# A two-layer graph attention kernel: the closing order, the score row's spread and the score products changed

## The edit

Five things are changed. (1) The score products of a batch go out as four matmuls per weight, each over two token tiles (256 columns) and each into its own 32 partitions of PSUM, instead of two over 512 columns each into the same eight partitions; so the copy out of PSUM is 128x256 instead of 8x1024, the rows are turned by two 128x128 transposes instead of eight of 8x128, and the f2 rows are stored by four DMAs instead of one. (2) `GAP` is 8 instead of 6. (3) The exponential and the ELU of the last pair before the closing units are issued later. (4) The score row of the last batch is spread in two parts, tiles 0 to 5 ahead of the last projection and 6 and 7 behind it; the scores of the last quarter are copied on VectorE before, not after, ScalarE's copy of the values. (5) The tables for the FFN beside the last batch (`BESIDE_LAST`) and for the quarters (`QUARTERS`) have other numbers.

```diff
             def scores(to):
-                for c in range(2):
-                    last = product(to[0:NF, c * 512:(c + 1) * 512].rearrange("p (t n) -> p t n", n=P),
-                                   [(w[:, k, HF:HF + NF], h[:, k, c * half:(c + 1) * half, :]) for k in range(KF) for h, w in three])
-                return last
+                pairs = [(w[:, k, HF:HF + NF], h[:, k, :, :]) for k in range(KF) for h, w in three]
+                for i, (w, h) in enumerate(pairs):
+                    for q in range(4):
+                        last = nc.tensor.matmul(to[32 * q:32 * q + NF, 0:2 * P].rearrange("p (t n) -> p t n", n=P), w, h[:, 2 * q:2 * q + 2, :],
+                                                start=i == 0, stop=i == len(pairs) - 1)
+                return last

             def scores_T(to, rows):
-                for t in range(T):
-                    last = nc.tensor.transpose(to[:, t * NF:(t + 1) * NF], rows[:, t * P:(t + 1) * P], ident[0:NF, 0:NF])
+                for c in range(2):
+                    last = nc.tensor.transpose(to[:, c * P:(c + 1) * P], rows[:, c * P:(c + 1) * P], ident[:, :])
                 return last
+
+        def first_scores(turned, to):
+            return (to[:, :, :].rearrange("p (q c) h -> p c q h", c=2),
+                    turned[:, 0:2 * P].rearrange("p (c q r) -> p c q r", c=2, r=32)[:, :, :, 0:H])
...
-                    sp.dma_start(f2_rows[0:1, :, :].rearrange("b h n -> (b h) n"), rows0[H:2 * H, :]).then_inc(f2_saved, DMA)
-                    sp.wait_ge(f2_saved, DMA)
+                    for q in range(4):
+                        sp.dma_start(f2_rows[0:1, :, q * 2 * P:(q + 1) * 2 * P].rearrange("b h n -> (b h) n"), rows0[32 * q + H:32 * q + 2 * H, :]).then_inc(f2_saved, DMA)
+                    sp.wait_ge(f2_saved, 4 * DMA)
...
-                    nc.scalar.activation(rows0[:, :], psB[0:2 * H, :], ACT.Copy, scale=sc[0:2 * H, S_F:S_F + 1]).then_inc(rows_done, 1)
+                    nc.scalar.activation(rows0[:, :], psB[:, 0:2 * P], ACT.Copy, scale=scale(S_F)).then_inc(rows_done, 1)
...
-        GAP = 6
+        GAP = 8
...
-        BESIDE_LAST = dict(ff1_0=-1, hidden_0=1, ff2_0=1, y_0=5, gain_0=7, rstd_0=12, rescale_0=13, add_0=14,
-                           ff1_1=7, hidden_1=8, ff2_1=10, y_1=13, rstd_1=14, gain_1=14, rescale_1=15, add_1=16, save_f2o=-22, load_f2o=-16)
+        BESIDE_LAST = dict(ff1_0=-1, hidden_0=4, ff2_0=8, y_0=7, gain_0=8, rstd_0=10, rescale_0=16, add_0=14, ff1_1=9, hidden_1=8, ff2_1=9,
+                      y_1=11, rstd_1=14, gain_1=15, rescale_1=16, add_1=14, save_f2o=-21, load_f2o=-20)
-        QUARTERS = dict(ff1=(-3, -1, 1, 3), hidden=(-2, 0, 2, 4), ff2=(-1, 1, 3, 4), y=(0, 2, 4, 5), turn=(1, 3, 5, 6),
-                        norm=(2, 4, 5, 6), rstd=(2, 4, 5, 6), rescale=(3, 5, 6, 7))
-        SPREAD_F2 = first2[B - 1] + GAP - 7
+        QUARTERS = dict(ff1=(-4, -2, 2, 2), hidden=(-3, -2, 2, 6), ff2=(1, 1, 4, 4), y=(1, 2, 4, 5), turn=(1, 1, 6, 8), norm=(2, 3, 5, 5),
+                      rstd=(2, 4, 4, 9), rescale=(3, 5, 7, 7))
+        SPREAD_F2 = first2[B - 2] + U2 - 1
+        LATE_ELU_EXP, LATE_ELU = K - U2 + 6, K - U2 + 7
+        def last_of_row(j):
+            return j is not None and 2 * j == K - U2 - 2
...
                     j = pair_at(n - ELU_EXP + (0 if layer == 1 else 2))
-                    if j is not None and kinds[2 * j][0] == layer:
+                    if j is not None and kinds[2 * j][0] == layer and not last_of_row(j):
                         elu_exp(j)
+                if n == LATE_ELU_EXP:
+                    elu_exp((K - U2) // 2 - 1)
...
             def valo_low(j):
-                dve.wait_ge(valohi_done, 4 * b + q + 1)
+                if b == B - 1 and q == T // 2 - 1:
+                    dve.wait_ge(proj_done, count1(j) + 1)
+                else:
+                    dve.wait_ge(valohi_done, 4 * b + q + 1)
                 nc.vector.tensor_scalar(f12o[b % 2][:, 2 * q:2 * q + 2, :], both[:, :, F:V], scale(S_FO), None, ALU.mult).then_inc(f12o_done, 1)
+                if b == B - 1 and q == T // 2 - 1:
+                    dve.wait_ge(valohi_done, 4 * b + q + 1)
...
-            def spread_f2():
-                pe.wait_ge(f12o_done, 4 * B)
-                for t in range(T):
+            def spread_f2(q0, q1):
+                pe.wait_ge(f12o_done, 4 * (B - 1) + q1)
+                pe.wait_ge(elu_done, first2[B - 2] // 2 if q1 > 2 else first2[B - 2] // 2 - 1)
+                for t in range(2 * q0, 2 * q1):
                     last = nc.tensor.matmul(psC[:, t * P:(t + 1) * P], f12o[(B - 1) % 2][:, t, 1:2].to_broadcast([P, P]), ident[:, :], start=True, stop=True)
                 last.then_inc(f2_spread, 1)
...
+                if n == SPREAD_F2:
+                    spread_f2(0, 3)
                 j = pair_at(n - PROJECT)
                 if j is not None and kinds[2 * j][0] == 1:
                     project(j)
                 if n == SPREAD_F2:
-                    spread_f2()
+                    spread_f2(3, 4)
```

More of the change, by code:

```diff
@@ L187, in build @@
             wao = sb("wao", [P, KH, 2], F32, tmp)
-            rows0 = sb("rows0", [2 * H, N], F32, tmp)
+            rows0 = sb("rows0", [P, 2 * P], F32, tmp)
             sq = sb("sq", [P, KF * HF], BF16, tmp)
@@ L536, in _ @@
                     dve.wait_ge(f10_ps, 1)
-                    nc.vector.tensor_copy(f1h[0][:, :, :], psD[:, 0:T * NF].rearrange("p (t c) -> p t c", t=T)[:, :, 0:H]).then_inc(f1_done, 1)
+                    nc.vector.tensor_copy(*first_scores(psD, f1h[0])).then_inc(f1_done, 1)
                     split_low(wof[:, :, :], wo_hi[:, :, 0:F], wo_lo[:, :, 0:F], S_WO, 3)
@@ L618, in build @@
         yy = sb("yy", [P, T // 2, F], F32)
-        rows = yy[0:2 * H, :, :].rearrange("c t f -> c (t f)")
+        rows = yy[:, 0, :]
         fin = sb("fin", [P, 3, N], F32)
@@ L695, in build @@
                       turn_h0_0=-38, turn_h0_1=-34, m0=-31, m1=-30, m2=-29, m3=-28, mj_high0=-31, mj_high1=-29, mj_high2=-28, mj_high3=-27,
-                      mj_low0=-30, mj_low1=-29, mj_low2=-28, mj_low3=-25, x1_00=-24, x1_01=-23, x1_10=-22, x1_11=-22, x1_out0=-22, x1_out1=-20,
-                      save_x1=-21, x1_stats0=-22, x1_stats1=-17, x1_rstd=-16, x1_norm0=-15, hv_high0=-15, hv_low0=-14, x1_norm1=-14, hv_high1=-14,
-                      hv_low1=-14, turn0=-14, turn1=-14, rows=-11, rows_out=-11, f1T=-8, f1_out=-5, save_f2=-8, load_cat=-7)
+                      mj_low0=-30, mj_low1=-29, mj_low2=-28, mj_low3=-25, x1_00=-24, x1_01=-23, x1_10=-22, x1_11=-22, x1_out0=-22,
@@ L699, in build @@
+                      x1_out1=-20, save_x1=-21, x1_stats0=-22, x1_stats1=-17, x1_rstd=-16, x1_norm0=-15, hv_high0=-15, hv_low0=-14,
+                      x1_norm1=-14, hv_high1=-14, hv_low1=-14, turn0=-14, turn1=-14, rows=-11, rows_out=-11, f1T=-8, f1_out=-5, save_f2=-8,
+                      load_cat=-7)
         SECOND = dict(load_x=-45, x_stats0=-32, x_stats1=-32, x_rstd=-31, x_norm0=-30, h0_high0=-29, h0_low0=-29, h0_high1=-28, h0_low1=-28,
                       turn_h0_0=-28, turn_h0_1=-27, m0=-26, m1=-25, m2=-24, m3=-21, mj_high0=-26, mj_high1=-24, mj_high2=-23, mj_high3=-21,
-                      mj_low0=-25, mj_low1=-24, mj_low2=-23, mj_low3=-21, x1_00=-21, x1_01=-20, x1_10=-17, x1_11=-17, x1_out0=-18, x1_out1=-17,
@@ L702, in build @@
[L702 to L705, removed]
@@ L706, in build @@
-        BESIDE_LAST = dict(ff1_0=-1, hidden_0=1, ff2_0=1, y_0=5, gain_0=7, rstd_0=12, rescale_0=13, add_0=14,
-                           ff1_1=7, hidden_1=8, ff2_1=10, y_1=13, rstd_1=14, gain_1=14, rescale_1=15, add_1=16, save_f2o=-22, load_f2o=-16)
-        QUARTERS = dict(ff1=(-3, -1, 1, 3), hidden=(-2, 0, 2, 4), ff2=(-1, 1, 3, 4), y=(0, 2, 4, 5), turn=(1, 3, 5, 6),
-                        norm=(2, 4, 5, 6), rstd=(2, 4, 5, 6), rescale=(3, 5, 6, 7))
-        SPREAD_F2 = first2[B - 1] + GAP - 7
+                      mj_low0=-25, mj_low1=-24, mj_low2=-23, mj_low3=-21, x1_00=-21, x1_01=-20, x1_10=-17, x1_11=-17, x1_out0=-18,
@@ new lines, in build @@
+                      x1_out1=-17, save_x1=-18, x1_stats0=-17, x1_stats1=-17, x1_rstd=-17, x1_norm0=-15, hv_high0=-15, hv_low0=-13,
+                      x1_norm1=-13, hv_high1=-13, hv_low1=-12, turn0=-13, turn1=-12, rows=-9, rows_out=-9, f1T=-7, f1_out=-6, save_f2=-9,
+                      load_cat=-7)
+        CLOSING = dict(ff1_0=-1, hidden_0=1, ff2_0=2, y_0=4, rstd_0=5, gain_0=6, rescale_0=7, add_0=8, ff1_1=4, hidden_1=5, ff2_1=6, y_1=9,
+                      rstd_1=10, gain_1=11, rescale_1=12, add_1=13, save_f2o=-22, load_f2o=-16)
@@ L794, in save_f2 @@
                 sp.wait_ge(rows_done, s + 1)
-                sp.dma_start(f2_rows[s:s + 1, :, :].rearrange("b h n -> (b h) n"), rows[H:2 * H, :]).then_inc(f2_saved, DMA)
+                for q in range(4):
```

(17 more changed lines are left out.)

## The computation

```python
h = relu(layernorm(x)); x = x + L0(h)              # graph sum over neighbours
h = relu(layernorm(x))
def gat_heads(x, adj, W, a):                       # 4 heads, then 1 head
    Wh = einsum('bnf,hfo->bhno', x, W)
    f1 = einsum('bhno,ho->bhn', Wh, a[:, :O])      # score of the row
    f2 = einsum('bhno,ho->bhn', Wh, a[:, O:])      # score of the column
    e = f1[:, :, :, None] + f2[:, :, None, :]
    e = where(e > 0, e, 0.01 * e)
    e = where(adj > 0, e, -1e9)
    return einsum('bhnm,bhmo->bhno', softmax(e), Wh)
h = elu(gat_heads(h, adj, W_heads, a_heads))
out = elu(gat_heads(concat(h), adj, W_out, a_out))
y = relu(out @ w1 + b1) @ w2 + b2 + out
x = x + layernorm(y) * gamma + beta
```

## Baseline

| what | value |
|---|---|
| median of 3 runs | 1714.47 us (1713.57 to 1715.9) |
| profiled execution, its own time | 1714.55 us |
| span of the profile | 1712.8 us |
| TensorE (PE) busy | 1583.2 us, 92% |
| VectorE (DVE) busy | 1456.0 us, 85% |
| ScalarE (ACT) busy | 1381.9 us, 81% |
| GpSimd (POOL) busy | 1007.2 us, 59% |
| the 12 score matmuls of the last batch, in the timeline | 1410.06 us to 1412.81 us |
| granted TensorE clock, in 40 slices, tenths | 9769999999999999999999999999999999999998 |

### Its profile

The page is one execution under the profiler, slowest core; times in us unless marked ns, Lnnn a source line. Parts: engine busy times, 40 slices in busy tenths (PEclk is TensorE's granted clock), DMA queues, the critical chain, the costliest instruction groups (busy, mean ns, idle before and its releaser), DMA issues.

```text
span 1712.8 us, 36230 instructions
## 1 busy us (share of the span) xinstructions
PE 1583.2 (92%) x13136; PEld 1322.3 (77%) x13136; DVE 1456.0 (85%) x2526; ACT 1381.9 (81%) x1862; POOL 1007.2 (59%) x1428
## 2 busy tenths in 40 slices
PE   5548999999999999999999999999999999999986
PEld 3336878788787887788787887878877888887865
DVE  5877699879899798988999798988989798898765
ACT  4177499879988799878997798887998789989871
POOL 4065367547575566656676476755666565786342
PEclk9769999999999999999999999999999999999998
DMA  8267499749986698768977698876987679689753
GB/s 264 54 150 118 93 187 162 118 96 180 191 144 114 120 183 174 125 112 155 200 141 117 112 188 170 146 114 130 190 157 123 107 142 174 124 136 140 126 94 55
DMA packets 779890, 240.87 MB, mean 141 GB/s; under 512 B 746528, under 2 KB 773152, under 8 KB 779584
## 3 DMA queue, kind: packets, MB, share of 16 engines
q1 hardware_dynamic: 771872, 231.18, 72.8%
q0 software_dynamic: 7840, 7.37, 3.6%
HBM read 38.01 MB, written 15.89 MB: 31 GB/s over the span
## 4 chain that ended last, share of the span: by engine, by line
PE 54%; DVE 16%; ACT 10%; issue 9%; POOL 6%; DMA 5%; SPq 1%; DVEq 0%; ACTq 0%; POOLq 0%
PE ps L130 11%; PE ps L1368 8%; PE ps L1369 8%; PE ps L1374 8%; PE ps L139 5%; DVE p_lo L1103 5%; PE ps L1388 4%; PE ps L1401 4%; ACT p_hi L978 3%; ACT xr L965 2%; PE ps L1449 2%; DVE xr L1096 2%; DMA pt_hi<-p_hi 2%; DMA cat<-f_rows 2%; ACT xr L971 2%
## 5 line engine op out<-in xcount | busy, mean ns | idle before, releaser
L1368 PE MATMUL ps<-pt_hi,hv_hi 128*128 128x256 f16 x2048 | 465.1, 274 | 28.6 <-DMA pt_hi<-p_hi 28.6
L1369 PE MATMUL ps<-pt_hi,hv_lo 128*128 128x256 f16 x2048 | 465.1, 274 | 0.0
L1103 DVE SCALAR_TENSOR_TENSOR p_lo<-xr,rden,p_hi 128x1024 f16<-128x1024 f32 x320 | 412.3, 1289 | 32.7 <-ACT p_hi L978 32.7
L978 ACT ACTIVATE p_hi<-xr,rden 128x1024 f16<-128x1024 f32 x320 | 365.3, 1142 | 37.9 <-POOL rden L887 37.6
L885 POOL TENSOR_SCALAR den<-sums 128x1 f32<-128x1 f32 x320 | 157.8, 493 | 368.1 <-ACT xr L971 366.2
L971 ACT ACTIVATE xr<-xr,shift 128x1024 f32<-128x1024 f32 x320 | 365.5, 1142 | 2.4 <-POOL shift L900 2.4
L1096 DVE CUSTOM_DVE_ANT_0 xr<-cat,mask_add 128x1024 f32<-128x1024 f32 x256 | 311.1, 1216 | 8.1 <-DMA cat<-f_rows 8.1
L965 ACT ACTIVATE xr<-xr,f1h 128x1024 f32<-128x1024 f32 x256 | 292.6, 1143 | 5.3 <-DVE mx L1096 5.3
L887 POOL TENSOR_TENSOR rden<-den,minus_one 128x1 f32<-128x1 f32 x320 | 269.7, 843 | 26.7
L1374 PE MATMUL ps<-pt_lo,hv_hi 128*128 128x256 f16 x2048 | 266.3, 273 | 1.0 <-DMA pt_lo<-p_lo 0.9
L898 POOL TENSOR_SCALAR zt<-mx,f1h 128x1 f32<-128x1 f32 x256 | 194.4, 759 | 114.8 <-DVE mx L1096 111.8
(11 more groups left out here) (199 smaller groups left out, 3192.5 us busy)
## 6 DMA issues: line engine op xcount, KB each, us to landing
cat<-f_rows SPq DMA_DIRECT2D x32, 512.0 KB, 4.5
out<-xx SPq DMA_DIRECT2D x28, 256.0 KB, 2.4
xx<-in_x SPq DMA_DIRECT2D x28, 256.0 KB, 3.2
out<-fin POOLq DMA_DIRECT2D x28, 256.0 KB, 5.1
pt_hi<-p_hi SPq DMA_TRANSPOSE x320, 3.3
pt_lo<-p_lo SPq DMA_TRANSPOSE x320, 3.3
adj_i<-in_adj SPq DMA_DIRECT2D x4, 1024.0 KB, 11.9
f2o<-f2o_rows SPq DMA_DIRECT2D x7, 512.0 KB, 4.1
```

The costliest lines, as they stand in the source:

```text
L978: nc.scalar.activation(p_hi[:, k % P_SLOTS, :], xr[:, k % X_SLOTS, :], ACT.Copy, scale=rden[:, k % 8:k % 8 + 1]).then_inc(hi_done, 1)
L1103: nc.vector.scalar_tensor_tensor(p_lo[:, k % P_SLOTS, :], xr[:, k % X_SLOTS, :], rden[:, k % 8:k % 8 + 1], p_hi[:, k % P_SLOTS, :], ALU.mu ...
L1368: nc.tensor.matmul(to, vh, hi, start=t == 0, stop=False)
L1369: nc.tensor.matmul(to, vl, hi, start=False, stop=False)
```

## Forecast, written ahead of the run

TensorE was taken as nearly full between set-up and last attention pairs (195.39 of 200 us busy). Gains of 3 us set-up, 10 us in seven batches and 6 us at the end sum to 19 us: 1695 us, range 1686 to 1707 us.

## On the chip

Faster: a run takes 1.2% less time than it did.

| | before | after |
|---|---|---|
| median | 1715.05 us (4 runs) | 1693.25 us (1691.28 to 1698.08, 4 runs) |
| ratio of the times | 1 | 0.9878, 95% interval 0.9862 to 0.9894 |
| profiled execution, its span | 1714.55 us, 1712.8 us | 1692.9 us, 1691.1 us |
| TensorE, VectorE, ScalarE, GpSimd busy | see above | 1564.2, 1456.0, 1377.5, 1001.9 us |

The kernel is 1.2% faster, 21.7 us in the two profiled spans. Every number in this text that is a point of time comes from one profiled execution of a kernel; every median and ratio comes from all its undisturbed runs.

The account below looks back on a forecast made before the run.

Parts of the forecast that it names:

- Set-up: Set-up chain: score matmuls side by side save 3.3 us, smaller copy 0.7 us, stores give back about 1 us; net 3 us.
- a chance of 80%: Score matmuls: four column groups run side by side, 80% likely; merely serial groups would give 1707 us.
- 1 us given back by three more stores: Set-up: three more stores of score rows, ahead of the load waiting for them, lose about 1 us of the saving.
- Steady batches: Seven batches: score matmuls fall from 2.75 us to about 0.7 us at full clock; 1.4 us gained in each, 10 us.
- of the 2 us I count 1.4 us: Steady batches: TensorE is short of full by 2%, ScalarE by 14%, so 1.4 us of 2 us saved counts per batch.
- The end: Last attention: softmax begins about 7 us earlier, TensorE's gaps of 6.5 and 3.6 us absorb it; 6 us counted.
- The mechanism named: Last attention: the last pair's exponential, queued ahead on ScalarE, delays the first row; moved behind, softmax begins about 7 us earlier.
- about even: Kernel's end: later spread products and a final chain in another order were taken to gain or lose about nothing.
- The strongest rival: Serial groups drain the array, 1.5 us in each of eight batches, and VectorE waits more at the end: 1727 us; slower 0.03.

## Afterwards

### Why the prediction was right

The change was forecast at 1695 us and measured at 1693.25 us. It is faster for two nearly equal reasons, which the runs showed one by one: with only the new score products the kernel took 1705.2 us (9.6 us less by the ratio), and with only the new closing part 1704.74 us (9.1 us less), against 1713.75 us for the kernel before in that session. The mechanisms that the forecast named are there. That the number came so close is partly luck: the forecast gave 13 us to the score products (3 us in the set-up, 10 us in the batches) and 6 us to the end, so one part was over by 3.4 us and the other under by 3.1 us, and the two errors cancel.

**Set-up: 3 us forecast, 3.2 us measured.** The score matmuls and the copy lie one behind the other on the chain of waits there, so their whole saving counts: matmuls from 4.45 us to 1.48 us, copy from 1.11 us to 0.48 us. (The granted clock was 0.50 over all of the new matmuls, and over the first nine of the old twelve; the last three ran at 0.96.) That four column groups run side by side was a chance of 80% in the forecast; the trace shows it. In the last batch the six sets of four matmuls start 0.11 us apart, which is the time of one matmul of 256 columns. The Trainium skill, "TensorEngine Tiling (Array Packing)", section "Tiling Modes", says that tiles operate independently and that different ones can run matmuls in parallel; the trace agrees. It also says there that a change of tiling mode drains the engine; the next full-width matmul started 0.34 us behind the last set, so a drain here costs at most about 0.2 us. The forecast of 1 us given back by three more stores was too dark: from the start of the copy to the first row it is 6.86 us instead of 7.13 us, with 0.6 us of copy saved in it, so about 0.4 us were given back.

**Steady batches: 10 us forecast (1.4 us in each of seven), about 1.0 us in each measured.** TensorE does spend 0.88 us instead of 2.68 us on a batch's scores. But a batch shrinks only from 198.1 us to 197.1 us. The step that was mis-sized is "of the 2 us I count 1.4 us". With the twelve wide matmuls put back and the short copy kept (a kernel that leaves out part of the scores), a batch took 198.0 us again, so it is TensorE's time that brings the 1.0 us and not ScalarE's. With the same 24 matmuls in group-by-group order, which cost TensorE about 0.5 us more, a batch took 197.0 us: that half us costs nothing. TensorE being busy 98% of a stretch did not mean that each us taken from it shortens the stretch. On the page of the profile, TensorE's waits for the transposed rows of layer 1 rose from 28.6 us to 33.3 us over the kernel; which engine sets the pace in their place was not isolated.

**The end: 6 us forecast, 9.1 us measured with the new closing part alone.** In the traces of the whole change the closing part, from VectorE's copy of the last second-layer scores to the end, shrank by 12.9 us, from 87.45 us to 74.53 us, and the stretch ahead of it, from the last batch's score copy on, grew by 2.2 us. The mechanism named is there, but it was only part of it. ScalarE's exponential of the last pair stood ahead of the first closing row and waited for TensorE; ahead of the exponential stood the first half of the FFN's hidden layer, for which ScalarE had waited 5.8 us for TensorE already, and the forecast did not name that. The first row came to ScalarE 11.63 us behind the copy of the last scores; with the exponential and its ELU alone moved it came after 6.95 us, and in the new order, which puts the hidden layer behind the row too, after 3.92 us. The size was wrong because the rest of the new order was called "about even". It is not:

- the late exponential and ELU alone, in the old order, gave 3 us; taken out of the new order they cost 9.3 us
- the old table of the quarters in the new kernel cost 6 us (closing part 80.45 us instead of 74 to 74.5 us), with TensorE's waits of 3.6 and 2.3 us back
- the old table for the FFN beside the last batch cost 6 us (80.70 us), with one wait of 6.1 us for the late ELU.

These three losses, taken one at a time, sum to more than the whole closing part's gain of 13 us, so they cannot be added up: each edit taken out leaves TensorE one or two long waits, because the places of the others do not fit. Whether either table gains anything in the old order was not run.

A second thing was missed: a long wait costs twice. Behind its waits of 4.4 and 3.6 us TensorE fell to the lower of its two clock levels, 1.2 GHz: its granted clock was 0.68 over the eight matmuls of 512 columns behind the first, which took 5.40 us (3.60 us for eight of the same shape in the kernel after, where they stand behind no such wait), and 0.50 over the 3.58 us behind the second. Eight matmuls that took 1.89 us at 1669.4 us took 3.78 us right behind the second wait. The rows from the timeline of TensorE in the kernel before, then the same products in the kernel whose quarters alone are as before:

```profile
1692.73 3.78 PE L130 MATMUL ps<-cat,w_sb 128*128 128x256 f32 x8 [3.62 <-DVE cat L1127]
1696.31 2.73 PE L130 MATMUL ps<-fin,w_sb 128*128 128x256 f32 x8
```

```profile
1680.31 2.58 PE L130 MATMUL ps<-cat,w_sb 128*128 128x256 f32 x8 [3.62 <-DVE cat L1147]
1682.69 3.03 PE L130 MATMUL ps<-fin,w_sb 128*128 128x256 f32 x8
```

In the kernel after no wait of TensorE in this stretch is longer than 1.5 us, and its mean granted clock there is 0.97 instead of 0.90. Of the 12.9 us gained in the closing part, 7.5 us are shorter waits (13.3 to 5.8 us), 3.8 us the clock (by subtraction), 1.3 us spread products that moved ahead of the mark, and 0.3 us other idle time.

What makes the stretch ahead of the closing part longer stays open. The place of the load of the second-layer score row, which the trace made look guilty, is cleared: with it back in its old place the kernel took 1693.85 us. Twelve spread matmuls in front of the last projection take 1.34 us there, but with all sixteen behind it the stretch took 213.43 us, against 214.71 and 213.40 us in two executions of the kernel after. With only the new score products it took 210.16 us, so the new order may cost 3 to 4.5 us there. The gap of 8 steps instead of 6 was never changed by itself.

**The strongest rival**, 1727 us, had the groups one after another with a drain at each change, and the new order at the end costing VectorE more waits than it frees. Its first half does not apply, since the groups overlap even when each is filled before the next is begun; its second does not either, since the closing part became 12.9 us shorter.

### What to carry to other kernels

Where short products of few output rows stood on a chain, spreading them over the column groups cut their time to a third and the copy behind them to less than a half; where they only filled a busy TensorE, about half of what was saved came out. At a kernel's end look for an engine that waits in program order for work it does not need yet, and look at all that stands ahead, not only at the last thing. Price a TensorE wait of several us with the lower clock behind it. Tables of a software pipeline are one thing, not a sum of edits: taking one out tells what it is worth there, not what it brings alone.

### What the runs showed of the hardware that was not expected

- Four column groups that are filled one after another, six matmuls each, still overlap: 24 matmuls of 256 columns were done and the next stage begun after 1.42 us, where one after another would be 24 x 0.11 = 2.6 us. In turn (one per group) it is 0.88 us. By the profile's start times in the set-up, the second group's first matmul starts 0.21 us before the first group's fourth, though three matmuls of the first group were issued ahead of it and had not started.
- A wait of 3.62 us before the same two products cost them 2.7 us in one kernel (3.78 and 2.73 us) and 1.8 us in another (2.58 and 3.03 us), where each takes 1.89 us at the higher clock. In the first the granted clock was down to 0.78 on average already within the wait; in the second it was still 1.00 there, 0.76 over the first product and 0.50 over the start of the second. Why it falls at different times was not looked into.
- The set-up ahead of the first score matmul varies by over 1 us between executions of the same kernel (76.03 and 77.22 us) and between kernels that do not differ there (76.64, 77.21 and 77.62 us), so a profiled span of one execution can mislead by about that much. Marks inside the trace take this part out, but the stretches between them differ by up to 1.7 us as well.
